# Router logits on VectorE and high parts of the attention results on ScalarE, in a fused attention and mixture-of-experts block

## The chip, the cores and the metric

The kernel runs on one core of a Trainium2 chip. A core has TensorE (matrix products), VectorE, ScalarE, GpSimd (POOL) and SyncE (SP, which here only starts transfers). Each engine takes its own instructions in order, and engines wait for each other by semaphores. The metric is the device time of one execution in microseconds; less is better.

## The reference

A block with gated cross attention and a gated mixture of experts, on 8 batches of 256 tokens with 256 features. Attention is over the 16 heads of one token, not over tokens:

```python
q, k, v = layernorm(x) @ Wq.T + bq, ctx @ Wk.T + bk, ctx @ Wv.T + bv      # 16 heads of 64
scores = einsum('bshd,bsgd->bshg', q, k) / 8
out = einsum('bshg,bsgd->bshd', softmax(scores), v)                       # then heads ahead of tokens, reshape
x = x + tanh(g_xattn) * (out @ Wo.T + bo)
h = layernorm(x)
logits = h @ router_w.T                                                   # 8 experts
# two experts a token, with gates (a masked softmax over the logits)
x = x + tanh(g_ffn) * sum_e gate_e * ((silu(h @ w_gate[e].T) * (h @ w_up[e].T)) @ w_down[e].T)
```

## The kernel before

**Two halves.** First the batches go through attention and routing, one body each (`batches`: bodies 0 and 1, a loop over 2 to 5, bodies 6 and 7). Routed rows are scattered by expert to a table in DRAM. Then 39 tiles of 128 rows go through the experts, and each tile's result is added to the output by an indirect transfer.

**High and low parts.** Most products are of fp32 values split in two parts, a high one (a copy that rounds) and a low one (value minus high); three products are added. Each split is two instructions: for the attention result, both were VectorE's (`result`, L1184 and L1186). Experts' gate and up weights are split in place: `expert_hi` on ScalarE (two halves), `expert_lo` on VectorE (two halves).

**A body on TensorE** (`body`, L736). While batch b is in attention, batch b+1 is projected, and batch b-1 is projected out, normed and routed. The order is written out: scores 0, `project_out(b-1, 0)`, token turn, scores 1, `project_out(b-1, 1)`, scores 2, unit v0, scores 3, units k0 and k1, `weigh(b, 0)`, k2 and k3, `route_a(b-1)` (four transposes of normed rows, L679), `weigh(b, 1)`, q0 and q1, `route_b(b-1)` (the router's logits, L695), `weigh(b, 2)`, q2 and q3, `weigh(b, 3)`, v1 to v3, `route_c(b-1)` (ranks, L707).

**What a `weigh` waits for.** The four PSUM banks `po` hold one step only. So `weigh(b, n)` waits for the turned probabilities of step n and, by `ot_done`, for the low part of step n-1's result:

```python
pe.wait_ge(pt_done, STEPS * b + n + 1)
at_least(pe, ot_done, STEPS * b + n)
```

**Two work banks** (`pj`) go round the uses of the table `USES`; the one that copies a unit out releases its bank (`copy_out`: ScalarE has k0, k2, q0, q2 and q3, VectorE the rest), and TensorE waits for the release before the next use of that bank.

**VectorE's order in the second half of a body** (`body`, L1255): `normed_2(b-1)` (L1150), `result(b, 0)`, an inverse (L1115), copy of k3 (L1097), `turned` 2 (L1122), `result(b, 1)`, `turned` 3, copy of q1 (L1097), `largest` and `choices` of b-1 (L1198 to L1224), `result(b, 2)`, `norm_1(b+2)`, `result(b, 3)`, copies of v1 and v2, `normed(b+2)`, v3. The masked minimum of the scores (L1108) is a `tensor_tensor_reduce` over 64 columns; it shows as CUSTOM_DVE_ANT_0 with an accumulator read.

**GpSimd** in the same stretch scales the probabilities (`normal`, L1522, fed by the inverses) and then adds the bias to the residual rows (`rows_biased`, L1507). `context_lo` (L1512) is at a body's start.

**Experts' weights.** Experts 2 and 3 are loaded in body 1, where setup tiles lie free; expert 2 is split at the end of body 1, expert 3 in body 6. The others are loaded in the last body and behind it and are split in between or in the first expert steps; `LO_ORDER` is the order of the splits. Behind its last split ScalarE starts four padding transfers (`pad_regions`, L434), SP four more, and the first rows of the expert half are read after all of them.

## Time and profile before

| | |
|---|---|
| time, median of 3 runs | 540.5 us (540.45 to 541.9) |
| profiled execution | 541.82 us, of which 540.0 us are the span from first to last instruction |
| mean granted TensorE clock | 0.961 of full speed |
| TensorE busy | 484.6 us (90%) |
| VectorE busy | 388.1 us (72%) |
| ScalarE busy | 268.7 us (50%) |
| GpSimd busy | 170.3 us (32%) |

The batches take about the first 300 us of the span, the experts the last 210. A busy share is a mean over stages with different limits. A granted clock of 1 is 2.4 GHz, of 0.5 is 1.2 GHz.

### The profile page before, as it was taken

What the parts mean: (1) busy time and instruction counts of PE and PEld (TensorE: products, weight loads), DVE (VectorE), ACT (ScalarE), POOL (GpSimd) and SP (SyncE); (2) the same over time, 40 slices, a digit from 0 to 9 for tenths busy, and PEclk for the clock granted to TensorE, in tenths of its full rate; (3) what the DMA queues carried; (4) which work ended last, traced back from release to release, by engine and by line L of the source; (5) the groups of instructions that cost most, each with busy time, mean ns of one, the idle gap of its engine ahead of it and who ended that gap; (6) DMA issues with size and microseconds to landing.
All of it is one profiled execution on the core that took longest, in us unless ns stands there. A gap on an engine that the chain in (4) does not pass through costs nothing.

```text
span 540.0 us, 18941 instructions
## 1 busy us (share of the span) xinstructions
PE 484.6 (90%) x6772; PEld 424.1 (79%) x6773; DVE 388.1 (72%) x1344; ACT 268.7 (50%) x817; POOL 170.3 (32%) x145
## 2 busy tenths in 40 slices
PE   3988999899999999999997715999999999999991
PEld 3868888788898888988886613888888888888881
DVE  3766688787787787877878685886666766766761
ACT  3665474463654734638444633454454454455440
POOL 1722122260431523515306050232332233233232
PEclk9999999899999999999997856999999999999998
DMA  8749293561732715515349961223332332332321
GB/s 282 231 151 315 93 310 86 167 167 52 219 92 97 214 39 185 165 79 161 79 149 401 418 218 39 50 41 59 60 51 47 59 53 45 58 57 46 53 39 20
DMA packets 38768, 69.47 MB, mean 129 GB/s; under 512 B 4672, under 2 KB 23360, under 8 KB 37184
## 3 DMA queue, kind: packets, MB, share of 16 engines
q1 hardware_dynamic: 31440, 58.95, 34.7%
q0 software_dynamic: 7152, 9.34, 10.2%
q8 instruction: 31, 0.51, 0.4%
q10 hardware_dynamic: 128, 0.53, 0.4%
q14 instruction: 17, 0.14, 0.1%
HBM read 38.62 MB, written 22.86 MB: 114 GB/s over the span
## 4 chain that ended last, share of the span: by engine, by line
PE 76%; DVE 7%; DMA 6%; issue 5%; SPq 2%; ACT 2%; POOL 1%; POOLq 0%; DVEq 0%; ACTq 0%
PE pj L822 19%; PE pj L609 15%; PE po L851 9%; PE pj L600 7%; PE pj L719 5%; PE po L655 5%; PE ps L636 5%; PE ps L843 4%; PE ps L814 2%; DMA out<-y,w_out 1%; DMA cx<-in_ctx_t 1%; DMA by_turns<-values_by_token 1%; PE pj L695 1%; PE pj L731 1%; DVE soft L1108 1%
## 5 line engine op out<-in xcount | busy, mean ns | idle before, releaser
L822 PE MATMUL pj<-gu,xg_t 128*128 x468 | 127.5, 410 | 1.1 <-DVE xg_t L1458 1.1
L1593 POOL DMA_INDIRECT out<-y,w_out x39 | 60.9, 1562 | 151.9 <-DVE y L1445 128.7
L901 ACT ACTIVATE soft<-soft,s_min 128x64 f32<-128x64 f32 x256 | 85.4, 336 | 41.1 <-DVE s_min L1108 41.1
L822 PEld LDWEIGHTS pj<-gu,xg_t 128*128 128x128 f32 x468 | 83.3, 191 | 15.3 <-issue 1.5
L1032 ACT ACTIVATE hid_t<-ps 128x512 fp32r<-128x512 f32 x39 | 23.4, 599 | 95.0 <-PE ps L843 95.0
L1453 DVE TENSOR_TENSOR w_down<-w_d,w_down 128x1024 fp32r<-128x1024 f32 x39 | 47.8, 1225 | 27.4 <-ACT w_down L1018 26.6
L851 PEld LDWEIGHTS po<-w_down,hid_t 128*128 128x128 f32 x468 | 61.2, 190 | 4.7 <-DVE hid_t L1463 1.7
L851 PE MATMUL po<-w_down,hid_t 128*128 128x256 f32 x468 | 62.3, 283 | 1.4 <-DVE hid_t L1463 1.4
L1522 POOL TENSOR_TENSOR soft<-soft,s_inv 128x512 f32<-128x512 f32 x32 | 34.7, 1085 | 86.5 <-DVE s_inv L1115 86.4
L609 PE MATMUL pj<-xln_t,w_qkv 128*128 128x256 f32 x384 | 51.2, 290 | 2.8 <-DVE xln_t L1171 1.5
L1108 DVE CUSTOM_DVE_ANT_0 soft<-ps,cst 128x64 f32<-128x64 f32 x256 | 39.6, 220 | 18.6 <-PE ps L636 17.8
L609 PEld LDWEIGHTS pj<-xln_t,w_qkv 128*128 128x128 f32 x384 | 47.8, 195 | 4.6 <-issue 1.9
L600 PE MATMUL pj<-w_qkv,cx_t 128*128 128x512 f32 x192 | 49.2, 404 | 0.2 <-DVE by_turns L1092 0.2
L609 PE MATMUL pj<-cx_t,w_qkv 128*128 128x256 f32 x384 | 49.0, 283 | 0.0
L901 ACT ACTIVATION_READ_ACCUMULATOR soft<-soft,s_min 128x1 f32 x256 | 48.2, 188 | 0.0
L609 PEld LDWEIGHTS pj<-cx_t,w_qkv 128*128 128x128 f32 x384 | 46.0, 188 | 1.9 <-issue 1.3
L893 ACT ACTIVATE q_n<-pj,b_qk 128x256 f32<-128x256 f32 x46 | 29.2, 749 | 36.2 <-PE pj L609 35.5
L719 PE MATMUL pj<-w_o,o_t 128*128 128x256 f32 x336 | 44.8, 289 | 0.0
L1018 ACT ACTIVATE w_down<-w_d 128x1024 fp32r x39 | 41.4, 1060 | 6.8 <-issue 5.8
L719 PEld LDWEIGHTS pj<-w_o,o_t 128*128 128x128 f32 x336 | 41.6, 193 | 2.9 <-issue 2.9
L1463 DVE TENSOR_TENSOR hid_t<-ps,hid_t 128x512 fp32r<-128x512 f32 x39 | 26.9, 690 | 21.9 <-ACT hid_t L1032 21.9
L600 PEld LDWEIGHTS pj<-w_qkv,cx_t 128*128 128x128 f32 x192 | 34.7, 188 | 9.7 <-issue 1.5
(147 smaller groups left out, 762.7 us busy)
## 6 DMA issues: line engine op xcount, KB each, us to landing
k_n<-k_n SPq DMA_DIRECT2D x64, 128.0 KB
values_by_token<-by_turns SPq DMA_DIRECT2D x16, 512.0 KB, 2.7
gu<-in_wgu SPq DMA_DIRECT2D x8, 1024.0 KB, 10.5
xg<-expert_rows SPq DMA_DIRECT2D x39, 129.0 KB, 2.1
w_d<-in_wd SPq DMA_DIRECT2D x8, 512.0 KB, 9.6
toks<-in_x_perm SPq DMA_DIRECT2D x8, 256.0 KB
cx<-in_ctx_t SPq DMA_DIRECT2D x8, 256.0 KB, 4.6
toks<-in_x SPq DMA_DIRECT2D x8, 256.0 KB
```

The lines of the kernel that those rows point to most:

```text
L600: mm = nc.tensor.matmul(made[:, :], cx_t[:, part, c, t * P:(t + 1) * P], w_qkv[:, wp, 2, c, half * HD // 2:(half + 1) * HD // 2], start=(k ...
L609: mm = nc.tensor.matmul(made[:, h * S:(h + 1) * S], w_qkv[:, wp, which, c, ch * P:(ch + 1) * P], src[:, part, c, :], start=(k == 0), stop= ...
L719: mm = nc.tensor.matmul(made[:, 0:D], o_t[:, op, n, t * P:(t + 1) * P], w_o[:, wp, n, :], start=(k == 0), stop=(k == 3 * QUADS - 1))
L822: mm = nc.tensor.matmul(out[:, :], xg_t[:, slot, xpart, c * P:(c + 1) * P], gu[:, bass.ds(col + (wpart * WGU + at + c * F), F)], start=(k ...
L851: mm = nc.tensor.matmul(p_y[:, 0:D], hid_t[:, slot, hpart, c * P:(c + 1) * P], w_down[:, slot, wpart, c * D:(c + 1) * D], start=(k == 0), ...
L893: ins = nc.scalar.activation(out, came[:, h * S:(h + 1) * S], ACT.Identity, bias=b_qk[:, int(kind == "k"), ch:ch + 1], scale=-(DK ** -0.5) ...
L901: ins = nc.scalar.activation(soft[:, n, k, :], soft[:, n, k, :], ACT.Exp, bias=s_min[:, n, k:k + 1], scale=-1.0, accum_out=s_sum[:, n, k:k ...
L1018: nc.scalar.activation(w_down[:, slot, HI, :], w_d[:, bass.ds(col, WD)], ACT.Copy).then_inc(down_hi, 1)
L1108: ins = nc.vector.tensor_tensor_reduce(soft[:, n, k, :], ps[a][:, g * BLOCK:(g + 1) * BLOCK], mask, 1.0, FLT_MAX, ALU.add, ALU.min, s_min[ ...
L1453: nc.vector.tensor_tensor(w_down[:, slot, LO, :], w_d[:, bass.ds(col, WD)], w_down[:, slot, HI, :].bitcast(F32), ALU.subtract).then_inc(do ...
L1522: nc.gpsimd.tensor_tensor(soft[:, n, :, :], soft[:, n, :, :], s_inv[:, n, :].unsqueeze(2).broadcast_to([P, 8, BLOCK]), ALU.mult)\
L1593: pool.indirect_dma_start(out_rows, bass.IndirectOffsetOnAxis(ap=w_out[:, out, 1:2].bitcast(I32), axis=0), y[:, out % 2, :], None, compute ...
```

## The change

For batches 0 to 5 the router's logits come from VectorE. A new function `logits` multiplies a normed row with each expert's router row, and sums, in one `tensor_tensor_reduce` over 256 columns: 16 a batch (two tiles of tokens, eight experts), in four groups of four. The router rows come spread over all partitions (`router_rows`, 1 MB), loaded in body 1 into the place that expert 2's weights had there. `route_a` and `route_b` on TensorE stay for batches 6 and 7 only, and so does ScalarE's `route_a`; the uses "turned" and "logits" of the work banks go.

The high parts of the attention results of batches 0 to 6 are ScalarE's (`result_hi`), each in its queue behind the exponents and between the copies of units; VectorE makes the low parts behind them. In the last batch both stay VectorE's.

Expert 2 is loaded in the last body and split behind it; expert 4's low part moves behind the first expert step.

```diff
@@ -54,7 +54,7 @@
 SPLIT_OF = {"q0": 1, "q1": 2, "q2": 3, "k0": 4, "k2": 5}
-LO_ORDER = (2, 3, 0, 1, 4, 5, 6, 7)
+LO_ORDER = (3, 0, 1, 2, 4, 5, 6, 7)
 OUTS = 4
@@ -246,6 +247,9 @@
+        w_rows = carve(blank_at, 0, E * D, (E, D))
+        products = carve(blank_at, E * D, E * D, (E, D))
@@ -341,6 +345,10 @@
+        def late(b):
+            return b - B + 2
         def rows_of(b):
@@ -366,7 +374,7 @@
-        USES = ("out0", "tokens", "out1", "v0", "k0", "k1", "k2", "k3", "turned", "q0", "q1", "logits", "q2", "q3",
+        USES = ("out0", "tokens", "out1", "v0", "k0", "k1", "k2", "k3", "q0", "q1", "q2", "q3",
                 "v1", "v2", "v3", "rank")
@@ -409,10 +417,10 @@
         def turned_bank(b):
-            return ps[1] if is_late(b) else work_bank(b + 1, "turned")
+            return ps[1]
         def logits_bank(b):
-            return ((ps[0], po[1])[b - B + 2] if is_late(b) else work_bank(b + 1, "logits"))[:, 0:TT * E]
+            return (ps[0], po[1])[b - B + 2][:, 0:TT * E]
@@ -421,6 +429,12 @@
             return gu[:, at:at + KC * F]
+        def result_at(part, n):
+            return o_t[:, part, 2 * n:2 * n + 2, :].rearrange("p q (j s) -> p j q s", j=4)
+        def results():
+            return po_all[:, :, 0:2 * BLOCK].rearrange("p j (q s) -> p j q s", q=2)
@@ -489,6 +503,8 @@
                     expert(1)
+                    sp.wait_ge(lg_done, B - 2)
+                    expert(2)
@@ -513,7 +529,7 @@
                     sp.wait_ge(spare_out, 16)
-                    expert(2)
+                    sp.dma_start(w_rows, router_rows.rearrange("p (e d) -> p e d", e=E)).then_inc(rows_in, 16)
                     sp.wait_ge(vo_split, 4)
@@ -668,12 +684,9 @@
                 pe.wait_ge(xn2_done, b + 1)
-                if is_late(b):
-                    pe.wait_ge(sm_done, STEPS * B)
-                    pe.wait_ge(x2_done, b)
-                    made = turned_bank(b)
-                else:
-                    made = free_for(b + 1, "turned")
+                pe.wait_ge(sm_done, STEPS * B)
+                at_least(pe, x2_done, late(b))
+                made = turned_bank(b)
                 for t in range(TT):
@@ -681,15 +694,12 @@
             def route_b(b):
-                pe.wait_ge(x2_done, b + 1)
-                if isinstance(b, int) and b == 0:
-                    pe.wait_ge(small_in, 48)
+                pe.wait_ge(x2_done, late(b) + 1)
+                pe.wait_ge(small_in, 48)
                 if is_last(b):
                     pe.wait_ge(ot_done, STEPS * B)
-                elif is_late(b):
+                else:
                     pe.wait_ge(sm_done, STEPS * B)
-                else:
-                    free_for(b + 1, "logits")
                 for t in range(TT):
@@ -758,12 +768,8 @@
                 ahead("k2", "k3")
-                if not first:
-                    route_a(b - 1)
                 weigh(b, 1)
                 ahead("q0", "q1")
-                if not first:
-                    route_b(b - 1)
                 weigh(b, 2)
@@ -904,12 +910,15 @@
             def route_a(b):
-                act.wait_ge(x2_turned, b + 1)
+                act.wait_ge(x2_turned, late(b) + 1)
                 nc.scalar.activation(xn2_t[:, :, :], turned_bank(b).rearrange("p (c s) -> p c s", c=KC),
                                      ACT.Copy).then_inc(x2_done, 1)
-                if not is_late(b):
-                    act.wait_ge(x2_done, b + 1)
-                    release_now(act, b + 1, "turned")
+            def result_hi(b, n):
+                act.wait_ge(o_done, STEPS * b + n + 1)
+                if n == 0:
+                    at_least(act, proj_done, TT * b)
+                nc.scalar.activation(result_at(HI, n), results(), ACT.Copy).then_inc(ot_hi, 1)
@@ -960,21 +969,21 @@
                 exps(b, 3)
+                result_hi(b, 0)
                 copy_out(b + 1, "k2")
...
                     split(O_PARTS[1])
-                if not first:
-                    route_a(b - 1)
+                else:
+                    second_rows(b - 1)
+                result_hi(b, 1)
                 copy_out(b + 1, "q0")
-                if not first:
-                    second_rows(b - 1)
+                result_hi(b, 2)
                 copy_out(b + 1, "q2")
                 copy_out(b + 1, "q3")
+                result_hi(b, 3)
                 if not first:
                     route_b(b - 1)
-                if isinstance(b, int) and b == 1:
-                    expert_hi(2)
@@ -1000,11 +1009,12 @@
             route_b(B - 2)
-            expert_hi(4)
+            expert_hi(2)
             route_a(B - 1)
             second_rows(B - 1)
+            expert_hi(4)
+            route_b(B - 1)
             expert_hi(5)
-            route_b(B - 1)
             expert_hi(6)
@@ -1174,16 +1184,30 @@
-                def made(part):
-                    return o_t[:, part, 2 * n:2 * n + 2, :].rearrange("p q (j s) -> p j q s", j=4)
-                came = po_all[:, :, 0:2 * BLOCK].rearrange("p j (q s) -> p j q s", q=2)
-                dve.wait_ge(o_done, STEPS * b + n + 1)
-                if n == 0:
-                    at_least(dve, proj_done, TT * b)
-                nc.vector.tensor_copy(made(HI), came).then_inc(ot_hi, 1)
+                if is_last(b):
+                    dve.wait_ge(o_done, STEPS * b + n + 1)
+                    if n == 0:
+                        at_least(dve, proj_done, TT * b)
+                    nc.vector.tensor_copy(result_at(HI, n), results()).then_inc(ot_hi, 1)
                 dve.wait_ge(ot_hi, STEPS * b + n + 1)
-                nc.vector.tensor_tensor(made(LO), came, made(HI).bitcast(F32), ALU.subtract).then_inc(ot_done, 1)
+                nc.vector.tensor_tensor(result_at(LO, n), results(), result_at(HI, n).bitcast(F32),
+                                        ALU.subtract).then_inc(ot_done, 1)
+            def logits(b, t, experts):
+                dve.wait_ge(xn2_done, b + 1)
+                if isinstance(b, int) and b == 0:
+                    dve.wait_ge(rows_in, 16)
+                if t == 1:
+                    dve.wait_ge(lg_step, 3 * b + 2)
+                apart(dve, passed)
+                for e in experts:
+                    ins = nc.vector.tensor_tensor_reduce(products[:, e, :], rows_of(b)[:, 0, t, 0:D], w_rows[:, e, :], 1.0, 0.0,
+                                                         ALU.mult, ALU.add, lg_raw[:, t, e:e + 1])
+                if t == TT - 1 and e == E - 1:
+                    ins.then_inc(lg_done, 1)
+                else:
+                    ins.then_inc(lg_step, 1)
@@ -1195,9 +1219,8 @@
                 dve.wait_ge(lg_done, b + 1)
-                chain(nc.vector.tensor_copy(lg[:, :, :], logits_bank(b).rearrange("p (t e) -> p t e", t=TT)))
-                if not is_late(b):
-                    release_now(dve, b + 1, "logits")
+                came = logits_bank(b).rearrange("p (t e) -> p t e", t=TT) if is_late(b) else lg_raw[:, :, :]
+                chain(nc.vector.tensor_copy(lg[:, :, :], came))
                 apart(dve, passed)
@@ -1294,12 +1317,20 @@
                 result(b, 0)
+                if not first:
+                    logits(b - 1, 0, range(0, 4))
                 inverse(b, 3)
...
                 turned(b, 2)
+                if not first:
+                    logits(b - 1, 0, range(4, 8))
                 result(b, 1)
                 turned(b, 3)
+                if not first:
+                    logits(b - 1, 1, range(0, 4))
                 ahead("q1")
+                if not first:
+                    logits(b - 1, 1, range(4, 8))
                 if first:
@@ -1316,9 +1347,6 @@
                 ahead("v3")
-                if isinstance(b, int) and b == 1:
-                    expert_lo(2, 0)
-                    expert_lo(2, 1)
@@ -1420,7 +1448,7 @@
             nc.vector.tensor_copy(down_tab[:, :], start).then_inc(tab_done, 1)
-            for e in (0, 1, 4):
+            for e in (0, 1, 2):
                 for half in range(2):
@@ -1479,8 +1507,11 @@
                 step(i, i % OUTS, first=(i == 0))
-                if i < 6:
-                    expert_lo(5 + i // 2, i % 2)
+                if i == 0:
+                    expert_lo(4, 0)
+                    expert_lo(4, 1)
+                elif i < 7:
+                    expert_lo(5 + (i - 1) // 2, (i - 1) % 2)
             with dve.Fori(2, TILES // OUTS) as m:
@@ -1635,6 +1666,7 @@
         "router": chunks(a["L0_ffn_router_w"]),
+        "router_rows": np.broadcast_to(np.asarray(a["L0_ffn_router_w"]).reshape(1, E * D), (P, E * D)),
         "wgu": experts("w_gate", "w_up"),
```

## Rows read from the trace of the kernel before

**Rows 1.** The page's chain that ended last, shares of the span by engine.

```profile
PE 76%; DVE 7%; DMA 6%; issue 5%; SPq 2%; ACT 2%; POOL 1%; POOLq 0%; DVEq 0%; ACTq 0%
```

**Rows 2.** Busy time by stretch (stretch, then PE, PEld, DVE, ACT, POOL busy; clock; DMA).

```profile
170.10:205.30 35.20, 34.93 (x706) 31.11 (x701) 27.70 (x133) 18.65 (x79) 12.19 (x13) 1.00 0.45 134
```

**Rows 3.** Timeline of TensorE: start, duration, line, what; idle before in brackets.

```profile
95.52 1.13 PE L636 MATMUL ps<-k_n,q_n 64*32 64x64 f32 x64
...
102.16 1.09 PE L619 MATMUL pj<-cst,toks 128*128 128x128 f32 x4 [2.46 <-DVEq L408]
...
133.90 1.12 PE L636 MATMUL ps<-k_n,q_n 64*32 64x64 f32 x64
...
169.02 1.13 PE L636 MATMUL ps<-k_n,q_n 64*32 64x64 f32 x64
...
189.05 0.60 PE L679 MATMUL pj<-cst,toks 128*128 128x128 f32 x4
...
193.67 1.03 PE L695 MATMUL pj<-w_r,toks 128*128 128x8 f32 x8
...
198.61 0.90 PE L655 MATMUL po<-soft_t,by_turns 32*64 32x64 f32 x64
...
204.19 1.13 PE L636 MATMUL ps<-k_n,q_n 64*32 64x64 f32 x64
```

**Rows 4.** Timeline of VectorE in the same turn of the loop.

```profile
188.16 0.68 DVE L1184 CAST o_t<-po 128x512 fp32r<-128x512 f32 x1
...
188.87 0.69 DVE L1186 TENSOR_TENSOR o_t<-po,o_t 128x512 fp32r<-128x512 f32 x1
...
190.77 0.65 DVE L1184 CAST o_t<-po 128x512 fp32r<-128x512 f32 x1
...
193.61 1.08 DVE L1097 SCALAR_TENSOR_TENSOR q_n<-pj,b_qk 128x512 f32<-128x512 f32 x1 [0.85 <-PE pj L609]
...
197.10 0.68 DVE L1184 CAST o_t<-po 128x512 fp32r<-128x512 f32 x1
...
197.82 0.69 DVE L1186 TENSOR_TENSOR o_t<-po,o_t 128x512 fp32r<-128x512 f32 x1
```

**Rows 5.** Groups of instructions by line and shape: busy us, mean ns; idle before.

```profile
L1453 DVE TENSOR_TENSOR w_down<-w_d,w_down 128x1024 fp32r<-128x1024 f32 x39 | 47.8, 1225 | 27.4 <-ACT w_down L1018 26.6 <-issue 0.7
...
L1108 DVE CUSTOM_DVE_ANT_0 soft<-ps,cst 128x64 f32<-128x64 f32 x256 | 39.6, 220 | 18.6 <-PE ps L636 17.8 <-issue 0.6
...
L1186 DVE TENSOR_TENSOR o_t<-po,o_t 128x512 fp32r<-128x512 f32 x32 | 22.1, 692 | 1.1
```

**Rows 6.** Timeline of ScalarE in the same turn (two rows).

```profile
174.34 0.57 ACT L925 ACTIVATE xln_t<-pj 128x512 fp32r<-128x512 f32 x1
...
187.13 0.34 ACT L901 ACTIVATE soft<-soft,s_min 128x64 f32<-128x64 f32 x1
```

**Rows 7.** Durations of VectorE's L1166 (ns, least, median, most); GpSimd's timeline.

```profile
L1166 DVE TENSOR_TENSOR gu<-gu x16: 1175/1215/2316, 95.9 to 361.2; 128x1024 fp32r<-128x1024 f32 x16
...
96.00 2.25 POOL L1512 TENSOR_TENSOR cx_t<-cx,cx_t 128x512 fp32r<-128x512 f32 x1 [4.13 <-ACT cx_t L931]
...
190.75 1.29 POOL L1507 TENSOR_TENSOR toks<-toks,b_o 128x512 f32<-128x512 f32 x1
```

**Rows 8.** One microsecond behind the idle TensorE: busy times, then the granted clock.

```profile
102.00:103.00 1.00, 0.84 (x4) 0.71 (x4) 0.70 (x5) 1.00 (x7) 0.00 (x0) 0.50 0.93 217
```

**Rows 9.** ScalarE's timeline behind the last exponent, and one row of the chain.

```profile
313.12 3.88 ACT L937 ACTIVATE gu<-gu 128x1024 fp32r<-128x1024 f32 x4
...
317.46 4.42 ACTq L434 DMA_DIRECT2D expert_rows<-blank_rows  x4
...
321.98 3.56 DMA expert_rows<-blank_rows
```

**Rows 10.** SP's queue in body 1, and the landings of these transfers.

```profile
73.30 0.84 SPq L533 DMA_DIRECT2D gu<-in_wgu  x2
...
DMA to landing us min/median/max: 5.3/7.7/10.0
```

More of the change, by code:

```diff
@@ L122, in __call__, with flamingo_block @@
         self.eng.wait_ge(self.sem, self.count)
-def flamingo_block(nc, x, x_perm, ctx_t, gates, wq, wk, wv, bqk, bv, wo, bo, router, wgu, wd, const, out_rows):
+def flamingo_block(nc, x, x_perm, ctx_t, gates, wq, wk, wv, bqk, bv, wo, bo, router, router_rows, wgu, wd, const, out_rows):
     xs = nc.dram_tensor("expert_rows", [ROWS, ROW], F32, kind="Internal").ap()
@@ L159, in flamingo_block @@
         lg = sb("lg", [P, TT, E])
+        lg_raw = sb("lg_raw", [P, TT, E])
         lg_abs = sb("lg_abs", [P, TT, E])
@@ L280, in flamingo_block @@
         k_moved, v_sent, v_in = sem("k_moved"), sem("v_sent"), sem("v_in")
-        bv_in = sem("bv_in")
+        bv_in, rows_in, lg_step = sem("bv_in"), sem("rows_in"), sem("lg_step")
         s_done, sm_done, epartdone, inv_done, p_done = (sem(n) for n in (
@@ L379, in flamingo_block @@
         add_uses(0, [((i + 1) % 2, name) for i, name in enumerate(
-            name for name in USES if name not in ("out0", "out1", "turned", "logits", "rank"))])
+            name for name in USES if name not in ("out0", "out1", "rank"))])
         add_uses(1, [(i % 2, name) for i, name in enumerate(USES)])
```

## The prediction

> **What bounds the kernel now.** I read the page first, then the stretches by stage, then the timelines of TensorE, VectorE, ScalarE and GpSimd for one turn of the batch loop, then the chain and the tail. The chain is TensorE's for 76% [rows 1]. In one turn (170.1 to 205.3 us) TensorE is busy 34.93 of 35.20 us, VectorE 27.70, ScalarE 18.65 [rows 2]: while batches run, a microsecond taken off TensorE is a microsecond of the end, and one that VectorE or ScalarE gets costs nothing until TensorE waits for it. So two questions count: what leaves TensorE, and whether VectorE still answers in time. Turns are 35.17 us apart (scores of a batch at 169.02 and 204.19) [rows 3]. One is longer: 95.52 to 133.90, 38.38 us, with 2.46 us of idle TensorE ahead of the token turn at 102.16 [rows 3].
>
> A sum over a turn hides the queue order. What matters is the third `result`, because `weigh(b, 3)` waits for its low part. Before, that low part starts at 197.82 and takes 0.69, so it ends at 198.51 [rows 4]; TensorE starts `weigh(b, 3)` at 198.61 [rows 3]. VectorE is just in time there: whatever it loses between 188.16 and 197.82, TensorE loses too.
>
> **What leaves TensorE.** In the bodies of batches 1 to 6 the turn of normed rows (0.60) and the logits (1.03) go [rows 3]: 1.63 us in each of six bodies, 9.8 us if nothing else ended later. Two of the eighteen uses of the work banks go, so the two banks still alternate.
>
> **What VectorE gets.** Sixteen multiply-and-sum instructions over 256 columns a batch. No row has that shape. The nearest is the masked minimum of L1108, the same instruction kind over 64 columns: 39.6 us for 256, 0.155 each [rows 5]. A column costs (1225 - 692) / 512 = 1.04 ns, from 1024 and 512 wide instructions [rows 5]. 192 more columns are 0.20, so one is 0.35 us and sixteen are 5.6. Bounds: 0.155 each (the wide one no dearer than the narrow one), 2.5 us; and 0.69 each (as the 512-wide row), 11. I take 5.6; the width has a row, and no row shows columns for free.
>
> Between 188.16 and 197.82 three high parts leave VectorE, 0.71 each (188.16 to 188.87, 197.10 to 197.82): 2.1. The 0.85 us that VectorE waited for `q1` [rows 4] is filled too. Price in that stretch: 5.6 - 2.1 - 0.85 = 2.65 us.
>
> The first low part can't start before ScalarE's high part. ScalarE's last exponent ends at 187.5 [rows 6], `weigh(b, 0)` is long over, and a 128x512 conversion takes 0.57 [rows 6]: 188.1, when VectorE comes free as well (188.16). So the first low part starts near 188.2, `weigh(b, 1)` is not held, and ScalarE's share, with 16.5 us idle a turn [rows 2], is costed at nothing. If the exponents ran later, each tenth would be one of the path.
>
> **Contention with GpSimd.** The logits read two SBUF tensors. In body 1 such an instruction, L1166, took 2316 ns instead of 1215 while GpSimd's `context_lo` ran from 96.00 and itself took 2.25 [rows 7]. So 1.1 us are lost per overlap. Of the four groups of logits the second meets one: it starts at 190.77 (old start of the second `result`) - 0.67 (first low part earlier) + 1.4 (first group) = 191.5, and GpSimd's `rows_biased`, at 190.75 for 1.29 [rows 7], moves by the same 0.7 with the inverse that feeds it, to 191.5. Bounds: 0 (they miss each other) and 1.29 (the whole of it). I take 1.1, the row. The Trainium skill (SBUF — State Buffer, Who interferes with whom) says that a Vector instruction with two SBUF inputs contends with a GpSimd one that reads SBUF, and that the later one blocks fully; by that the price were the full 1.29 or the like, 1 us more in the sum. The row agrees that they contend, but there both were slow.
>
> Together 2.65 + 1.1 = 3.75 us a body. Where TensorE stands: the low part of the second `result` starts at 191.5 + 1.4 + 1.1 = 194.0 and `weigh(b, 2)`, now ready at 193.0, waits to 194.7; `q3` waits some 0.6 for VectorE's copy of `q1`; `weigh(b, 3)` waits most, about 3 us, for the fourth group, the choices and the third low part. That is 5.4 us of new idle against 1.63 saved. Behind `weigh(b, 3)` the value units, the rank and the next scores are queued, so the turn moves by the whole 3.75. Six bodies: 22.5.
>
> **The clock.** Behind the 2.46 us of idle [rows 3] the granted clock was 0.50 in 102 to 103 [rows 8]; that is 1.2 GHz. That body was 3.21 longer than a plain one, of which 2.46 is the idle, so the slow clock cost some 0.75. The new idle in a body is longer. I take 0.8 for each of six, 4.8; bounds 0 and 1.6 (twice the row, for the wide value units stand behind this wait and not the short scores).
>
> **Expert 2 leaves body 1.** Its two splits on VectorE made the long turn: 38.38 - 35.17 = -3.2, once.
>
> **The tail.** ScalarE splits expert 2 among the late ones, so three splits instead of two come behind the last exponent. Two (four halves) take 3.88 from 313.12 [rows 9]; a third adds 1.94, and ScalarE's padding transfers, at 317.46 for 4.42, begin near 319.4. The last of the four goes out in the final half microsecond, near 323.3, and lands 3.5 later, 326.8, where the chain's last one landed at 321.98 + 3.56 = 325.54 [rows 9]: +1.3 (0 if something else held the padding, 1.94 at most). Expert 4's two low halves stand behind the first step instead of one half: up to 1.2 [rows 7], partly under the cold first step; I take 0.5. The added transfer of 1 MB goes under ScalarE's conversions, which are in order; if uncovered it is one landing, 10 us at most, but the last split starts after 317.
>
> **Router rows.** They take expert 2's place in SP's queue at 73.30 and land 5.3 to 10.0 later [rows 10], 78.6 to 83.3; the first logits of body 1 are due near 80.4. First in their queue: 0 taken, 3 at most, once. Body 0 and the last body: 0, since high parts there are not on the path or do not move.
>
> **Sum.** +22.5 + 4.8 - 3.2 + 1.3 + 0.5 = +25.9. The profiled execution took 541.82 (span 540.0): 567.7. The median shown is 540.5, 1.3 less: I forecast 566.
>
> **Rivals.**
> 1. *No contention and no slow clock*: the second group misses `rows_biased`. 6 x 2.65 - 3.2 + 1.8 = +14.5: 555. For it: only one pair overlaps, by some tenths. Against: both move together.
> 2. *The logits run at half rate.* An instruction that streams two full-width SBUF tensors and sums as well might take two cycles a column: 0.27 more each, 4.3 a body, 26 in all: 592. Against it: plain two-input SBUF instructions run at 1.04 ns a column [rows 5]; for it: L1108 has one input in PSUM, so no row shows both with a sum. The Trainium skill (Vector Engine (DVE) Microarchitecture Reference, Points that are easy to get wrong) states such a halving for one instruction layout with two SBUF sources that are not bf16; no run here shows it yet.
> 3. *Faster: VectorE's stretch is short enough.* If a logit instruction costs as the 64-wide one, 0.155, sixteen are 2.5, the stretch gets shorter by 0.45 (2.5 - 2.1 - 0.85), TensorE keeps at least that and at most its 1.63. With expert 2's -3.2 and the tail's +1.8: 536, at best 540.5 - 9.8 - 1.4 = 529. It decides below (2.1 + 0.85) / 16 = 0.18 us an instruction. For it: TensorE has no slack, so its 9.8 us are real. Against: every wide VectorE row costs by columns.
> 4. *About even*: half the price is hidden by idle that I did not see: 539 to 542.
>
> **Chances.** Forecast with contention 0.55 (560 to 574, from the clock's bounds); rival 1 0.20; rival 2 0.12; rival 3 0.09; rival 4 0.04. The range leaves out rivals 2 and 3: 549 to 576. 0.3% of 540.5 is 1.6 us, about what a measurement of this kernel can tell from no change: faster 0.09, same 0.04, slower 0.87.
>
> **What would show it.** Multiply-and-sum instructions near 0.42 us long and 0.35 apart, the second group stretched beside GpSimd's L1507; VectorE with hardly any idle from `normed_2` to the third low part; turns near 39 us; TensorE idle ahead of the third and above all the fourth `weigh`, released by VectorE's low part; granted clock under 1 behind it; body 1 no longer than the others; ScalarE's padding two microseconds later against the last exponent. It is wrong if the turns come out at 33.5 (VectorE kept up), if the instructions are nowhere near 0.35 apart, or if ScalarE's high parts come late and hold `weigh(b, 1)`.

## The result, and the profile after

The changed kernel takes 569.1 us (median of 4 runs, 568.0 to 570.9) where the kernel before takes 541.2 on the same chip (540.5 to 543.7): ratio 1.0507, 95% interval 1.0472 to 1.0541. It is 5% slower; 566 was forecast, with a range of 549 to 576. The profiled executions took 570.93 (span 569.1) and 541.82 (span 540.0), so 29.1 us are to be found. Of two kernels below one run in four fell in a slower state (590.73 us with the logits alone, 566.99 with the small bias add) and is left out of their times.

The page's chain of the changed kernel answers to [rows 1]:

```profile
PE 40%; DVE 3%; issue 3%; DMA 2%; SPq 1%; ACT 1%; POOLq 0%; DVEq 0%; ACTq 0%
```

These shares sum to 50%: the chain followed back breaks off before it reaches the batch loop, so its 3% for VectorE say nothing of the loop. The loop is therefore read from the timelines. First the busy times of a whole turn (stretch, its length, then PE, PEld, DVE, ACT, POOL, clock, DMA share, GB/s), against [rows 2]:

```profile
177.78:216.20 38.42, 33.69 (x689) 29.75 (x688) 31.46 (x162) 20.27 (x83) 12.41 (x12) 1.00 0.43 123
```

TensorE has 1.2 us less to do and VectorE 3.8 more, and TensorE is idle for 4.7 us where it was idle for 0.3. Its timeline, the rows that answer to [rows 3]:

```profile
177.78 1.13 PE L652 MATMUL ps<-k_n,q_n 64*32 64x64 f32 x64
...
197.91 0.91 PE L671 MATMUL po<-soft_t,by_turns 32*64 32x64 f32 x64
...
203.48 0.90 PE L671 MATMUL po<-soft_t,by_turns 32*64 32x64 f32 x64 [1.67 <-issue]
...
206.43 1.69 PE L625 MATMUL pj<-xln_t,w_qkv 128*128 128x256 f32 x12 [0.45 <-DVE q_n L1107]
...
210.63 0.90 PE L671 MATMUL po<-soft_t,by_turns 32*64 32x64 f32 x64 [2.52 <-issue]
211.47 4.46 PE L616 MATMUL pj<-w_qkv,cx_t 128*128 128x512 f32 x18
```

VectorE's timeline of the same turn, against [rows 4] (each logits instruction is followed by a short row that reads the sum out):

```profile
196.99 0.68 DVE L1193 TENSOR_TENSOR o_t<-po,o_t 128x512 fp32r<-128x512 f32 x1
197.59 0.41 DVE L1205 CUSTOM_DVE_ANT_0 blank_at<-toks,blank_at 128x256 f32<-128x256 f32 x1
...
197.93 0.41 DVE L1205 CUSTOM_DVE_ANT_0 blank_at<-toks,blank_at 128x256 f32<-128x256 f32 x1
...
200.26 0.38 DVE L1205 CUSTOM_DVE_ANT_0 blank_at<-toks,blank_at 128x256 f32<-128x256 f32 x1
...
200.58 1.50 DVE L1205 CUSTOM_DVE_ANT_0 blank_at<-toks,blank_at 128x256 f32<-128x256 f32 x1
...
202.70 0.68 DVE L1193 TENSOR_TENSOR o_t<-po,o_t 128x512 fp32r<-128x512 f32 x1
...
209.85 0.68 DVE L1193 TENSOR_TENSOR o_t<-po,o_t 128x512 fp32r<-128x512 f32 x1
```

And what ran on ScalarE and GpSimd, against [rows 6, 7]:

```profile
196.20 0.58 ACT L921 ACTIVATE o_t<-po 128x512 fp32r<-128x512 f32 x1
```

```profile
200.24 1.56 POOL L1538 TENSOR_TENSOR toks<-toks,b_o 128x512 f32<-128x512 f32 x1
```

The reader is to see four things. TensorE's two waits marked "issue" end 0.1 us after a low part of VectorE does (202.70 + 0.68 = 203.38; 209.85 + 0.68 = 210.53): the page names no releaser for them, but the order of the rows fits `ot_done`, for which these weighings wait. The logits are 0.34 us apart. One of them takes 1.50 us, beside GpSimd's bias add. And ScalarE's first high part is over at 196.78, before VectorE is free (196.99).

Where the 29.1 us lie, by the starts of the first scores of each body and of the first expert rows:

| stretch | before | after | difference | forecast |
|---|---|---|---|---|
| up to body 1 | 61.35 | 59.94 | -1.41 | 0 |
| bodies 1 to 6 | 213.75 | 237.08 | +23.33 | +24.1 |
| last body and transition | 53.37 | 58.79 | +5.42 | +1.3 |
| experts to the end | 211.53 | 213.29 | +1.76 | +0.5 |

Turns at full clock are 38.42 (177.78 to 216.20), 3.25 longer than 35.17. Bodies 1, 3, 5 and 6 are longer still, 39.4 to 40.8, and in these alone the value units behind the last weighing run slow. The rows of body 3, and two stretches by granted clock (the last but two number), which answer to [rows 8]:

```profile
170.66 0.90 PE L671 MATMUL po<-soft_t,by_turns 32*64 32x64 f32 x64 [1.56 <-issue]
171.49 6.01 PE L616 MATMUL pj<-w_qkv,cx_t 128*128 128x512 f32 x18
```

```profile
171.49:173.49 2.00, 2.00 (x12) 1.60 (x7) 0.98 (x4) 0.71 (x2) 0.70 (x1) 0.63 0.00 0
...
211.47:213.47 2.00, 2.00 (x15) 1.64 (x10) 1.29 (x5) 0.71 (x2) 0.70 (x1) 1.00 0.00 0
```

The same 18 matmuls take 6.01 where the clock was 0.63 of 2.4 GHz at first, and 4.46 where it was 1.00: 1.55 us a time, in four bodies of six.

In the last body TensorE's timeline has idle stretches within groups of one line, for which the page names no releaser:

```profile
306.95 1.21 PE L729 MATMUL pj<-w_o,o_t 128*128 128x256 f32 x8
310.29 0.73 PE L729 MATMUL pj<-w_o,o_t 128*128 128x256 f32 x4 [2.13 <-issue]
...
313.73 1.22 PE L671 MATMUL po<-soft_t,by_turns 32*64 32x64 f32 x58 [1.56 <-issue]
316.53 0.48 PE L671 MATMUL po<-soft_t,by_turns 32*64 32x64 f32 x6 [1.58 <-issue]
...
323.58 0.47 PE L671 MATMUL po<-soft_t,by_turns 32*64 32x64 f32 x28
325.68 0.63 PE L671 MATMUL po<-soft_t,by_turns 32*64 32x64 f32 x36 [1.62 <-issue]
```

The wait at 313.73 stands ahead of a group and ends with VectorE's first low part. The other three break a group of 12 or of 64 in two; they are called breaks below. 2.13 + 1.58 + 1.62 = 5.33 us, as much as the last body lost. The profile of the kernel before has no such break in its last body.

### The profile page after: what moved, and what is told of

It reads as the page before. It is cut to its first block, busy times and chain, and to the rows that moved or that the text cites. A ratio compares the mean times of both kernels' runs of the same rounds, so it can differ in the third digit from the quotient of the medians.

```text
span 569.1 us, 18990 instructions
## 1 busy us (share of the span) xinstructions
PE 486.7 (86%) x6700; PEld 423.5 (74%) x6701; DVE 407.3 (72%) x1508; ACT 281.0 (49%) x839; POOL 170.2 (30%) x145
## 4 chain that ended last, share of the span: by engine, by line
PE 40%; DVE 3%; issue 3%; DMA 2%; SPq 1%; ACT 1%; POOLq 0%; DVEq 0%; ACTq 0%
PE pj L828 20%; PE po L857 10%; PE ps L849 4%; PE ps L820 2%; PE po L671 1%; PE pj L741 1%; PE pj L616 1%; DMA expert_rows<-blank_rows 1%; DMA out<-y,w_out 1%; DVE blank_at L1205 1%; ACT soft L907 0%; PE ps L652 0%; DVE soft L1118 0%; DMA xg<-expert_rows 0%; SPq L447 0%
## 5 line engine op out<-in xcount | busy, mean ns | idle before, releaser
L625 PE MATMUL pj<-xln_t,w_qkv 128*128 128x256 f32 x384 | 54.9, 300 | 4.2 <-DVE q_n L1107 2.7
L671 PE MATMUL po<-soft_t,by_turns 32*64 32x64 f32 x2048 | 31.1, 236 | 31.2 <-issue 30.4
L625 PEld LDWEIGHTS pj<-xln_t,w_qkv 128*128 128x128 f32 x384 | 50.3, 203 | 7.1 <-DVE q_n L1107 4.1
L616 PE MATMUL pj<-w_qkv,cx_t 128*128 128x512 f32 x192 | 55.1, 442 | 0.0
L671 PEld LDWEIGHTS po<-soft_t,by_turns 32*64 32x64 f32 x2048 | 26.4, 135 | 36.8 <-issue 34.7
L616 PEld LDWEIGHTS pj<-w_qkv,cx_t 128*128 128x128 f32 x192 | 39.4, 212 | 10.7 <-issue 1.3
```

Source lines behind the costliest of these rows:

```text
L616: mm = nc.tensor.matmul(made[:, :], cx_t[:, part, c, t * P:(t + 1) * P], w_qkv[:, wp, 2, c, half * HD // 2:(half + 1) * HD // 2], start=(k ...
L625: mm = nc.tensor.matmul(made[:, h * S:(h + 1) * S], w_qkv[:, wp, which, c, ch * P:(ch + 1) * P], src[:, part, c, :], start=(k == 0), stop= ...
L671: mm = nc.tensor.matmul(po[j][par * DK:(par + 1) * DK, pair * BLOCK:(pair + 1) * BLOCK], v_g[keys, 4 * n + g, parity * DK:(parity + 1) * D ...
```

## The experiments

The theory after the result: (a) in the loop VectorE's chain up to the third low part sets the turn, by the price of the logits and one stretched instruction; (b) the tail's loss is something in the last body, not the padding. The rivals: the loss lies in ScalarE's high parts, in expert 2's new place, or in the clock alone. The runs were made in four sets, each on one chip beside its own runs of the kernel before (medians 541.4 to 542.5 us). Edits are shown shortened; where one moves several lines, it is told in words.

**1. The parts of the change alone.** High parts alone: the kernel before with

```
+ result_hi(b, n) on ScalarE, n = 0..3
- nc.vector.tensor_copy(made(HI), came).then_inc(ot_hi, 1)
```

> The kernel before with one part of the change: ScalarE makes the high parts of the attention results; the logits stay TensorE's and expert 2 stays in body 1. Theory (VectorE's queue between normed_2 and the third low part sets the turn, and the sixteen logits make it long): nothing is added to that queue and TensorE keeps its work, so turns stay near 35.2 us and the time is within 2 us of the kernel before. Rival (ScalarE's high parts come late and hold a weigh): turns longer by 0.5 us or more, 544 or above.

Measured: 540.88 us, ratio 0.9978 (0.9948 to 1.0008). As expected: ScalarE's part costs nothing where TensorE sets the turn (bodies 3 to 5 take 34.8 to 35.0), and gives nothing.

Logits alone: the changed kernel with the high parts back on VectorE.

```
- result_hi(b, n) on ScalarE, n = 0..3
- if is_last(b):
-     nc.vector.tensor_copy(result_at(HI, n), results()).then_inc(ot_hi, 1)
+ nc.vector.tensor_copy(result_at(HI, n), results()).then_inc(ot_hi, 1)
```

> The changed kernel with the high parts back on VectorE: only the logits (and expert 2) are moved. Theory of VectorE's queue: three more conversions of 0.7 us ahead of the third low part, so turns some 2.1 us longer than the changed kernel's 38.5 and the time near 581 to 583. Rival of late high parts on ScalarE: no longer than the changed kernel, 569 or less.

Measured: 583.81 us, ratio 1.0754 (1.0706 to 1.0803), within a microsecond of what was expected, with runs from 580.0 to 588.2. In the profiled one (588.2) turns are 42.0 to 44.6 in bodies 3 to 6; the value units run slow in these four (5.86 to 6.77, against 4.46), so part of that is the clock. By the ratios (1.0754 and 1.0507) the high parts on ScalarE are worth some 13 us once the logits are on VectorE.

Expert 2 alone: the kernel before with its load, high and low parts moved to the tail.

```
-LO_ORDER = (2, 3, 0, 1, 4, 5, 6, 7)
+LO_ORDER = (3, 0, 1, 2, 4, 5, 6, 7)
```

> The kernel before with expert 2 loaded in the last body and split behind it, in the changed kernel's order; nothing else is moved. By the prediction's terms: -3.2 for body 1, +1.3 for the padding, +0.5 for the first expert steps, so 1.4 faster, near 539. Rival (the last body and the tail lose more, as the changed kernel's trace has it: 5.4 us from the last body's first scores to the first expert rows, 1.8 behind that): 4 us slower, near 544.5.

Measured: 541.36 us, ratio 0.9998 (0.9973 to 1.0022), between the two. The long body is 35.48 instead of 38.38, so 2.9 us came off; the last body lost 0.8 and the experts 1.76, the same 211.53 to 213.29 as in the changed kernel. The row of TensorE for that, in this kernel:

```profile
367.12 1.65 PE L823 MATMUL pj<-gu,xg_t 128*128 x6 [1.36 <-issue]
```

In the changed kernel the same wait of 1.37 us ends at 395.76, just behind the last low half of the expert weights (it starts at 394.35 and takes 1.22): moving one expert to the end makes the last one late. So this part of the tail is expert 2's move; the 5.4 us of the last body do not come from that move alone.

**2. The stretched instruction.** First the bias add was moved in time: it waits until all logits are done.

```
 normal(b, 3)
+at_least(pool, lg_done, b)
 rows_biased(b)
```

> The changed kernel with GpSimd's bias addition to the residual rows held until the logits of the same body are done; no other order changes. Theory (the second group of logits and this addition block each other for 1.1 us, and that is on the path): 1.1 us less in each of six bodies, turns 37.4, time near 562.5. Rival (the overlap stretches an instruction but VectorE would have waited anyway): within 1 us of the changed kernel.

Measured: 569.68 us, ratio 1.0538 (1.0500 to 1.0577): no gain. All logits of the second group take 0.41 now, but another instruction of VectorE stands beside the add, as its timeline and GpSimd's show:

```profile
208.67 0.95 DVE L1227 SCALAR_TENSOR_TENSOR lg_abs<-lg 128x16 f32<-128x16 f32 x1
...
210.95 0.68 DVE L1193 TENSOR_TENSOR o_t<-po,o_t 128x512 fp32r<-128x512 f32 x1
```

```profile
208.32 1.27 POOL L1538 TENSOR_TENSOR toks<-toks,b_o 128x512 f32<-128x512 f32 x1 [6.46 <-DVE lg_raw L1205]
```

Sixteen columns that take 0.16 elsewhere took 0.95, and the third low part still stands behind it: 0.79 of 1.09 was given back. The value units ran slow in five of the six bodies (5.3 to 6.7 us) where the changed kernel has four, which can have taken the rest. This could not tell whether the stretch matters, so it was taken away without moving anything: the bias add on 8 of 256 columns, the other columns' bias left out.

```
-tensor_tensor(came, came, b_o ...)
+tensor_tensor(came[:, :, 0:8], came[:, :, 0:8], b_o[:, 0:8] ...)
```

> The changed kernel with GpSimd's bias add done on 8 of the 256 columns (the rest of the bias is left out), so that it is over before it can lie beside a logits instruction, and nothing is moved onto another instruction. Theory: the stretch of 1.09 us was on VectorE's chain, and each of six turns is 1.1 us shorter, 561 to 563.5 us. Rival: what the stretch takes, the wait for ScalarE's next part gives back, or the clock answers; 567 to 570 us, as with the add moved.

Measured: 561.27 us, ratio 1.0322 (1.0265 to 1.038). Turns at full clock are 37.29 to 37.41 where the changed kernel has 38.42: 1.0 to 1.1 us each, the size of the stretch. TensorE's waits in such a turn are 0.61, 0.48 and 2.53, so it is the first of them that shrank, by 1.06:

```profile
197.67 0.90 PE L671 MATMUL po<-soft_t,by_turns 32*64 32x64 f32 x64 [0.61 <-issue]
...
204.87 0.90 PE L671 MATMUL po<-soft_t,by_turns 32*64 32x64 f32 x64 [2.53 <-issue]
```

**3. The price of a logits instruction.** 128 of the 256 columns; half of each product is left out.

```
-rows_of(b)[:, 0, t, 0:D], w_rows[:, e, :]
+rows_of(b)[:, 0, t, 0:D // 2], w_rows[:, e, 0:D // 2]
```

> The changed kernel with each of the sixteen logits instructions of a looped batch reading 128 of the 256 columns (half of each product is left out, so the routing of those batches is another). Priced from the pitches of the traces (0.345 us for 256 columns, 0.146 us for 64), an instruction should come 0.21 us apart. Theory: VectorE's chain sets the turn, so the 16 x 0.13 = 2.1 us come off the turn, and the slow clock goes with the shorter waits of TensorE; turn of 36 to 36.5 us, 552 to 557 us in all. Rival: the stretch beside GpSimd's bias add and the clock make the loss, not the price of an instruction; then the turn stays above 37.5 us and the time above 562 us.

Measured: 555.42 us, ratio 1.0267 (1.0237 to 1.0297). VectorE's rows:

```profile
229.47 0.28 DVE L1205 CUSTOM_DVE_ANT_0 blank_at<-toks,blank_at 128x128 f32<-128x128 f32 x1
...
229.68 0.28 DVE L1205 CUSTOM_DVE_ANT_0 blank_at<-toks,blank_at 128x128 f32<-128x128 f32 x1
...
231.78 1.37 DVE L1205 CUSTOM_DVE_ANT_0 blank_at<-toks,blank_at 128x128 f32<-128x128 f32 x1
```

0.21 us apart, as priced. The turn at full clock is 36.31 (38.42 - 36.31 = 2.11, and 16 x 0.13 = 2.1): what an instruction saves, the turn saves. Bodies 2 to 4 are 37.7 to 38.1, with slow value units (5.45 to 5.72) behind waits of 2.0 us; body 6 has a break of 1.13 us. The stretched one is longer by 1.09, as with 256 columns, so the stretch doesn't go by the width of VectorE's instruction.

**4. The last body.** The expert loads behind the first four megabytes held until its last weighing.

```
 sp.wait_ge(lg_done, B - 2)
-expert(2)
 ...
 sp.wait_ge(o_done, STEPS * B)
+expert(2); expert(4); expert(5)
```

> The changed kernel with expert 2's load and all later expert loads held until the last weighing of the last body is done, so that little is transferred while TensorE does the second half of that body. Theory: the idle stretches of 1.56, 1.58 and 1.62 us in the middle of TensorE's groups there, for which nothing was waited, are instruction packets held up by the bulk loads; they vanish (the first one, 2.13 us, stays, since the first four megabytes still run then), and the last body with the transition comes down from 58.8 to 54.5 to 56 us, the time from 569 to 565 to 567 us. Rival: the stretches have another cause; they stay, and the later loads make the start of the experts later, 569 to 572 us.

Measured: 574.01 us, ratio 1.0607 (1.0579 to 1.0636). Slower, with both halves of the expectation missed, and yet it showed something. (The 1.56 us named there is the wait for VectorE, not a break; so two breaks were in question.) TensorE's rows:

```profile
316.90 0.49 PE L671 MATMUL po<-soft_t,by_turns 32*64 32x64 f32 x6 [3.19 <-issue]
...
323.42 0.91 PE L671 MATMUL po<-soft_t,by_turns 32*64 32x64 f32 x64
```

The first break, which was to stay, is gone. The second, which was to go, is 3.19 us, while the first loads still ran at 400 GB/s. The third is gone. The trace of transfers tells why: queue 8 carries packets that it calls instructions. The one for the first place ended at 305.90, 2.6 us before TensorE came there (308.5); the one for the second at 315.46, when TensorE had stood for 1.8 us, and TensorE went on 1.44 later (316.90); the one for the third at 322.10, 1.8 us ahead of TensorE (323.9). The price came later: from the last count matmul to the first expert rows it took 17.49 us instead of 12.62, behind the held loads.

Then the place in the stream: 38 matmuls, whose results nothing reads, ahead of TensorE's first transposes.

```
 pe.wait_ge(cst_in, 16)
+for _ in range(38):
+    nc.tensor.matmul(p_count, ident, cst[:, 0:E], start=True, stop=True)
 turn_tokens(0)
```

> The changed kernel with 38 matmuls of 8 columns, whose results nothing reads, ahead of TensorE's first transposes, where it waits for the first rows anyway. Nothing else of the program differs, but all of TensorE's later instructions lie 38 matmuls further on in its stream. Theory: the idle stretches inside TensorE's groups of the last body fall where its instructions come in a new packet of 16 KB behind the bulk loads, and the change moved those places by the 36 matmuls it took out of three copies of the body; with 38 put back the breaks move from x8/x4, x58/x6 and x28/x36 to where the kernel before has them (x2/x10 of the second projection), and the last body with the transition falls from 58.8 to 54.5 to 56.5 us, the time from 569 to 565 to 567 us. Rival: the breaks belong to the work, not to its place in the stream; they stay where they are, and so does the time, 568 to 571 us.

Measured: 582.81 us, ratio 1.0784 (1.0738 to 1.0831). The time missed because the added matmuls were not free; the last body did what the theory said, and more. TensorE's rows:

```profile
4.28 16.38 PE L803 MATMUL po<-cst 128*128 128x8 f32 x76 [4.28 <-DMA cst<-in_const]
...
328.11 1.28 PE L671 MATMUL po<-soft_t,by_turns 32*64 32x64 f32 x64 [2.12 <-issue]
...
337.30 0.51 PE L705 MATMUL ps<-w_r,toks 128*128 128x8 f32 x4
338.43 0.50 PE L705 MATMUL ps<-w_r,toks 128*128 128x8 f32 x4 [0.62 <-issue]
```

Each of the 38 is two matmuls in the trace, 76 of 0.215 us, and body 1 starts 15.2 us later. The last body with the transition is 54.14 instead of 58.79. No group of 64 is broken (328.11 is a whole one that waits for VectorE); one break of 0.62 us stands between the fourth and fifth of the eight logits matmuls. The arithmetic fits: in the changed kernel x4, 64 and x58 make 126 matmuls from the first break to the second, and x6, 12, 64, 4, 12 and x28 the same from the second to the third, with their weight loads 252 instructions; queue 8 carries 31 instruction packets of 0.51 MB in all, some 16.4 KB each. Shifted by 76, the break inside the last weighing should come 126 - 76 = 50 further on; it came 36 + 12 + 4 = 52 further on.

The packets settle the cause. In the changed kernel they end at 308.80, 315.26 and 324.21, and the breaks end 1.49, 1.27 and 1.47 us behind them (310.29, 316.53, 325.68). So it is in all 14 traces: some 50 breaks (0.16 to 3.19 us) end 1.2 to 1.7 us behind the end of a packet of queue 8. The kernel before has one as well, in body 0, where its packet ended at 43.26, 1.39 ahead of the end of the break:

```profile
43.20 0.84 PE L655 MATMUL po<-soft_t,by_turns 32*64 32x64 f32 x56 [1.14 <-DMA by_turns<-values_by_token]
44.65 0.34 PE L655 MATMUL po<-soft_t,by_turns 32*64 32x64 f32 x8 [0.62 <-issue]
```

The last body of the profiled executions, with its breaks taken out (without the kernel of held loads, which waits for these):

| kernel | last body and transition | breaks within groups | rest |
|---|---|---|---|
| before | 53.37 | 0 | 53.4 |
| high parts alone | 53.30 | 1.21 | 52.1 |
| expert 2 alone | 54.15 | 0.87 | 53.3 |
| logits alone | 58.91 | 0.16 + 1.98 + 2.77 | 54.0 |
| after | 58.79 | 2.13 + 1.58 + 1.62 | 53.5 |
| bias add moved | 57.19 | 0.74 + 1.98 + 1.69 | 52.8 |
| small bias add | 57.39 | 1.30 + 2.48 + 1.64 | 52.0 |
| half columns | 56.51 | 2.09 | 54.4 |
| after, shifted | 54.14 | 0.62 | 53.5 |
| reordered (below) | 57.33 | 0.73 + 2.27 + 1.14 | 53.2 |
| reordered, apart (below) | 56.91 | 1.71 + 1.73 | 53.5 |
| best order (below) | 56.17 | 0.96 + 2.32 + 1.60 | 51.3 |
| logits on TensorE (below) | 53.30 | 0.87 | 52.4 |

In the changed kernel the breaks are as large as the loss of the last body. In others some 2 us of them at most do not show in its length: the rest spreads over 3 us (granted clock of the stretch 0.81 before, 0.78 after, 0.85 in the best order), and no run separates that. Why a break costs nothing in some places the packets show too: by place the shifted kernel has three more in its last body, and their packets ended at 317.32, 323.03 and 330.09, 2.5 to 3.3 us before TensorE came there. What stays open is why a packet starts late. Other transfers at about 400 GB/s ran beside most breaks, but breaks of 1.1 to 1.6 us in body 6 of three kernels lie in stretches of 173 to 192 GB/s, with no expert load under way.

**5. A version that keeps VectorE ahead.** If VectorE's order sets the turn, another order must give it back.

```
 result(b, 1); turned(b, 3)
 logits(b - 1, 0, 4..8); logits(b - 1, 1, 0..4)
+result(b, 2)
 logits(b - 1, 1, 4..8)
 largest(b - 1); choices(b - 1)
-result(b, 2)
 # ScalarE: + copy_out(b + 1, "k3"), + copy_out(b + 1, "q1")
```

> The changed kernel with another order and share: ScalarE also copies out k3 and q1 (1.7 us of VectorE's turn), and VectorE puts the third low part ahead of the last logits group and of the choices. Theory: the loss was VectorE's work lying ahead of the low parts for which TensorE waits, so with each low part made before TensorE is ready for it the turn goes to TensorE's own 33.5 to 35 us; 541 to 549 us in all, the last body's loss staying. Rival: VectorE is full whatever the order (31.5 us busy and its waits for the scores), and the turn stays at 37 us or above, 560 us or more.

Measured: 553.29 us, ratio 1.0206 (1.0177 to 1.0236): short of the theory, far from the rival. TensorE waits only 0.3 us for the third low part; it now waits for VectorE's copies of v1 and v2 at the end of the turn (0.9 and 0.4), and turns are 36.1 to 37.8 in bodies 2 to 6. From 228 to 247 VectorE has hardly a gap, and three of its instructions there are stretched beside GpSimd's: one logits instruction of 1.50 and one of 0.90 (0.41 when alone), and the second normed rows, 1.41 for two that take 0.70 when alone.

> The reordered kernel with three further edits: GpSimd's bias add held until the choices are made, so that it lies beside VectorE's low part and v1 (both read PSUM) and no logits instruction; the third reciprocals behind the second normed rows, so that GpSimd's third product no longer lies beside them (1.41 us for two of 0.70); and the 38 matmuls ahead of the first transposes. Theory: VectorE's chain loses 1.1 + 0.5 + 0.7 = 2.3 us a turn, and with it the waits of TensorE at v3 and the slow clock: turns of 34 to 35 us where the reordered kernel had 36.1 to 37.8, and 538 to 543 us in all, level with the kernel before or a little under it. Rival: another instruction of VectorE is stretched in place of those, as when the add was first moved; turns of 35.5 us or more, 547 us or more.

```
-inverse(b, 2); normed_2(b - 1)
+normed_2(b - 1); inverse(b, 2)
 # GpSimd, ahead of rows_biased:
+at_least(pool, member_done, b)
```

Measured: 560.01 us, ratio 1.0347 (1.0308 to 1.0385), with the added matmuls in it: the first scores start 12.6 us later than in the reordered kernel. The rest, some 547, still misses the 538 to 543 expected. The turns are at the upper end of what was expected, 34.9 to 35.4 in bodies 2 to 6. One stretch was left, in VectorE's timeline and GpSimd's:

```profile
201.00 0.70 DVE L1164 TENSOR_SCALAR toks<-toks,mv,rs 128x256 f32<-128x256 f32 x2
...
217.32 1.83 DVE L1092 TENSOR_SCALAR toks<-toks,mv,rs 128x256 f32<-128x256 f32 x2
```

```profile
217.71 1.29 POOL L1543 TENSOR_TENSOR cx_t<-cx,cx_t 128x512 fp32r<-128x512 f32 x1 [0.42 <-ACT cx_t L942]
```

The last version leaves out the 38 matmuls, keeps body 0 in its old order, and holds that add back:

```
+pool.wait_ge(xln_done, b + 2)
 context_lo(b + 1)
```

> The reordered kernel, with GpSimd's bias add and the third reciprocals moved as in the run before this, without the matmuls ahead of the first transposes (they had cost 16.4 us there), with body 0 in the order it had, and with one edit more: GpSimd's low parts of the context wait until VectorE has made its normed rows, beside which they lay (1.83 us for two of 0.37). Theory: the logits then cost VectorE 0.345 us each in a turn that has room for them; the 1.1 us come off VectorE's chain at the end of the turn, with TensorE's waits for v1, v2 and v3 (0.27, 0.39 and 0.61 us); turns of 33.8 to 34.5 us where the run before had 35.0 and the kernel before 35.1, and 535 to 541 us in all, the last body still 2 to 4 us longer than before. Rival: the turn has another bound; it stays at 35 us and the time at 542 to 546 us.

Measured: 540.42 us (12 runs), ratio 0.9969 (0.9945 to 0.9993). The last run tells whose merit that is: the same moves of GpSimd's and VectorE's work and ScalarE's high parts, with the logits still on TensorE.

```
 # the kernel of "high parts alone"
+normed_2 ahead of inverse(b, 2); rows_biased behind member_done; context_lo behind xln_done
```

> The kernel before with ScalarE's high parts and the three moves off VectorE's chain (bias add behind the choices, third reciprocals behind the second normed rows, context low parts behind the normed rows), but with the logits and the turned rows still on TensorE. Theory: TensorE's own 34.9 us of work set that turn, so what VectorE gains is not seen; turns of 34.9 to 35.1 us and 539 to 542 us in all. Rival: the moves are worth as much there as with the logits on VectorE; turns under 34.5 us and less than 538 us.

Measured: 540.27 us (12 runs), ratio 0.9975 (0.9951 to 0.9999). A turn of the one and of the other by busy times (columns as above):

```profile
166.62:201.35 34.73, 33.81 (x689) 29.47 (x689) 28.67 (x161) 22.15 (x86) 12.13 (x12) 1.00 0.45 136
```

```profile
168.85:203.72 34.87, 34.73 (x701) 30.98 (x701) 24.66 (x130) 20.64 (x84) 12.13 (x12) 1.00 0.45 135
```

With the logits on VectorE and but one stretch left (0.90), the turn is 34.73; with the logits on TensorE it is 34.87. The turn is between theory and rival: TensorE's own 33.8 were not reached, since it still waits 0.33 and 0.38 for the copies of v1 and v2. Both kernels are about 0.3% under the kernel before, and cannot be told apart. In the profiled executions (542.46 and 540.63) the first of the two takes 4.5 us less over bodies 1 to 6, 2.6 of them in the body that expert 2 left (34.79 against 37.41). The last body with its breaks takes 2.9 back (56.17 against 53.30), the experts 2.3, with expert 2's low half late, and the start up to body 1 takes 1.5.

## Why the forecast came out, and where it did not

**Who sets the turn: right.** All of TensorE's saving was eaten by waits for VectorE's low parts. The waits ahead of the third weighing, `q3` and the fourth weighing were expected at 1.7, 0.6 and 3 us and are 1.67, 0.45 and 2.52. Section 5 of the experiments shows it from the other side: with the low parts earlier, the waits go.

**Price of a logits instruction: right.** 0.35 was taken from the slope of two other rows; it is 0.345 (four in 197.59 to 198.97), and 0.21 for half the columns. Rival 3's bound was 0.155 us; the price of columns decided against it. Rival 2 is refuted: this instruction, with two fp32 sources in SBUF and a sum, took 0.345 us for 256 columns, where half rate would have been 0.62. The Trainium skill (Vector Engine (DVE) Microarchitecture Reference, Points that are easy to get wrong) has a halved rate for one instruction layout with two SBUF sources that are not bf16; that the logits have this layout no run shows.

**Contention: size and place as worked out.** 1.1 was taken, 1.09 measured (1.50 - 0.41), on the second group as worked out, and worth 1.0 to 1.1 a turn when taken away. The Trainium skill (SBUF — State Buffer, Who interferes with whom) has the later of the two blocked until the first is done. The trace agrees for VectorE: its stretched instructions end 0.28, 0.15 and 0.03 us behind GpSimd's (after, half columns, moved add). GpSimd's add, which began ahead of the stretched one, was not untouched: 1.56 instead of 1.29. In its first third of a microsecond it lay beside the logits instruction before (200.26, 0.38 long, not stretched); that it waited for that one would fit the 0.27, but is not shown.

**The turn: 3.25 instead of 3.75.** VectorE's stretch from the first result to the end of the third low part grew by 3.19 (188.16 to 198.51 before, 196.99 to 210.53 after), so the sum is half a microsecond too large; six turns make 3 us of it. What it left out is small: VectorE's copy of `q1` was followed 0.94 us after its start where it had been 1.13, the choices' first two rows lie 0.32 apart instead of 0.55, and the rest is rounding of its terms. Rival 1 had 2.65.

**The clock: total near, picture wrong.** 0.8 in each of six bodies was said. It is 1.55 on the value units in four bodies and nothing in two, 6.2 against 4.8. The upper bound of the term was that: the wide value units stand behind the wait.

**Expert 2 out of its body: right,** 2.9 in the run of that part alone against 3.2.

**The tail: the step that failed.** "Padding transfers later, +1.3" didn't happen: from ScalarE's last exponent to the first expert rows it is 15.69 us against 15.49. ScalarE's conversions did end 1.9 later (six halves, to 346.02), but one padding transfer went out between them (344.58) and the other three behind them in 3.15 us, so the last was issued 8.97 us behind the last exponent where it had been 8.90. In its place stand 5.33 us of breaks in TensorE's instruction stream, which no term had, though the trace of the kernel before has one of 0.62 in body 0. The experts' +0.5 is 1.76: 0.8 in the first step (8.37 us to the first turned hidden rows instead of 7.57), where six matmuls took 2.82 instead of 2.02 at a granted clock of 0.64 instead of 0.85, and 1.37 of waiting for the last expert's low half, less 0.38 of waits that the kernel before had in that stretch. That one half more in front makes the last one late was not worked out.

**Body 0: taken as 0, is -1.41.** 0.74 of it are there at the first scores (28.51 against 29.25), where a DMA wait of 0.57 us is gone. That part is no more than the spread: in the twelve traces without added matmuls the first scores start between 27.1 and 29.4. The rest no run separates.

The sum missed by 3.2 us: +5.4 in the tail (7.2 instead of 1.8), -0.8 in the loop, -1.4 in body 0. That it came so near is in part luck: in the loop -3.0 of the turns stands against +1.4 of the clock, +0.3 of expert 2 and some +0.5 that no term names, and body 0 hides part of the tail.

## What to carry to other kernels

Price an instruction by its columns, but price the stretch by who stands ahead of the wait: the same logits cost 28 us ahead of the low parts, and nothing with another order, two copies moved to ScalarE and the overlaps with GpSimd taken out. When a helper's instruction is moved to end an overlap, look what stands at its new place; a 16-column instruction took the stretch over. And before moving work off the engine that sets the time, ask whether the gain outlives the waits that come with it: here both ways end at the same time (540.42 and 540.27) once the overlaps are gone.

## What was not expected of the hardware

**Instruction packets can be waited for.** The Trainium skill (Runtime: NRT & Kernel Launch, Instruction fetch mechanics) says that a sequencer refills its instructions in blocks of 16 KiB, 256 instructions, by a DMA queue of its own, at a cost that is mostly hidden. The runs agree with the size (some 16.4 KB a packet, breaks 126 matmuls with their weight loads apart) and with "hidden" where the packet ended 1.8 us or more before TensorE came to its place. In the breaks it ended later than that, and TensorE stood for 0.2 to 3.2 us. Taking 36 matmuls (as the trace counts them) out of the program, or adding 76 at the start, moves these places to other work.

**A stretch does not go by the width of VectorE's instruction.** It is 1.09 us for 256 columns, 1.09 for 128, 0.79 for 16 beside the same add. The normed rows, from one SBUF source, were stretched as well: 1.41 instead of 0.70 for two beside a product of GpSimd, 1.83 instead of 0.74 beside the context's low part. The kernel before has the first of these in every turn too (1.42), where TensorE hides it.

**Matmuls of eight columns are not free.** Each came as two in the trace, of 0.215 us each at the start of the program and granted clock 1.00. The router's own products of eight columns take 0.13 each in a turn of the kernel before (x8 in 1.03 [rows 3]); why the added ones took longer is not shown.
